# A fused attention and mixture-of-experts layer: first attention bodies with two banks more and another order of the front, last token tiles with the weights streamed

## The chip, the cores and the metric

The kernel runs on one core of a Trainium2 chip. The metric is the device time of one execution in microseconds (us); the time of a version is the median of its runs. A core has TensorE (PE, matrix products into eight banks of PSUM), VectorE (DVE), ScalarE (ACT), GpSimd (POOL) and SyncE (SP), which only issues transfers here. Each engine works through its own queue in order and waits on semaphores.

## The reference

For 32 sequences of 128 tokens with 256 features, one layer is computed in float32:

```python
x = x + tanh(g_xattn) * attention(layernorm(x), ctx, ctx, mask, bias)
x = x + tanh(g_ffn) * ffn(layernorm(x))

# attention: 16 heads of 16 features
scores = q @ k.T * 16 ** -0.5 + bias[head]      # 128 x 128 for each head, masked keys at -inf
out = softmax(scores) @ v @ o_w.T + o_b

# ffn: 2 shared experts for every token, and the best 2 of 8 by the router's logits
y = sum(f(x, e) for e in shared) + sum(w * f(x, e) for e, w in top_2(router(x)))
f(x, e) = (silu(x @ w1.T) * (x @ w3.T)) @ w2.T   # 256 -> 512 -> 256
```

## The kernel before

Every float32 operand of a product is split into a high and a low 16-bit part, and three products (high by high, low by high, high by low) stand for one. So nearly every operand passes ACT, which copies the high part ("..._high"), and then DVE or POOL, which subtracts for the low one ("..._low", `prob_low`).

**Attention.** A body handles one of 16 pairs of sequences (`NPAIR`), with software pipelining: body i computes the probabilities of pair i, the scores of pair i+1 whose row maxima DVE takes (`maxima`, `clamp`), the projections of pair i+2 (`AHEAD`), the output of pair i-1, and from body 3 on the router of pair i-3. For each of its eight groups of four heads PE makes `scores_t`, ACT takes the exponential and copies the bias of a later group into the bank (`set_bias`), POOL makes the low part, and PE multiplies by the values (`values`). The quotient by the sum is DVE's `normalise_heads(i, b)`, once for each half b of a body. From body 4 on, PE's slack is filled with shared experts (`fill_up_of`, `fill_down_of`). The order on each engine is written out by hand, and so are the waits.

The eight banks: psT takes all transposes (inputs, maxima, outputs, router rows), psP the projections, psC the results of `values` of both halves, psS the scores, psX[0] and psX[1] the transposed scores, psH and psY the fill. Since both halves write psC, `values(i, 4)` waits for `normalise_heads(i, 0)` (`on_ready`), and `values(i, 0)` for `normalise_heads(i-1, 1)`.

Ahead of body 0 comes a start, with loads, the first layernorm (`x_stats`, `ln_variances`, `take_roots` on ACT, `ln_scales`), projections and scores. The maxima reach row 127 of the stacked queries by a transposition on PE, a copy on ACT (`max_row`) and a transfer on SP (`max_row`, too); `scores_t(i, 0)` waits for it (`m_in`). The weights of the shared experts come as six chunks of 512 KB (`load_chunk`), each copied (`piece_high`) and subtracted (`piece_low`).

**Experts.** After the attention, "1" bodies finish the shared experts while DVE computes the routing, and POOL scatters the rows of tokens into slots sorted by expert. Then come 32 tiles of 256 slots ("E" bodies) and 7 tiles of 128 ("H" bodies, `HALF_TILES`); the expert of a tile, hence the address of its weights, is read into registers (`experts_at`). In both kinds the weights are the stationary operand of the first layer (`up`, `up_half`): its result has the hidden features on the partitions, as the second layer (`down`, `down_half`) needs them. ACT takes SiLU, DVE multiplies (`hidden`) and makes the low part; ACT scales by the gate (`copy_y`), and POOL adds the rows to the output by an indirect transfer. Of two tiles the later one's waits until the earlier one's has landed (`y_sent`).

## Time and profile before

| | |
|---|---|
| median of 3 runs | 910.17 us (907.85 to 911.09) |
| profiled execution, its own time | 907.15 us |
| its span, first to last instruction | 905.4 us |
| PE busy | 828.0 us, 91% |
| DVE busy | 559.9 us, 62% |
| ACT busy | 463.9 us, 51% |
| POOL busy | 416.8 us, 46% |
| chain that ended last | PE 72%, DVE 13%, issue 5%, DMA 4%, ACT 3% |

Busy times are for the whole span, whose stages differ much. A matmul's duration in a row reaches from its start to its modelled end and overlaps the next ones; what one costs in a series is the distance from one start to the next. The profiled execution lies 3.0 us below the median of the runs. The 1.7 us between span and time lie outside the instructions.

### The profile page before, as it was taken

The page shows a single profiled execution, that of the slowest core. Times are in us where ns is not written, and L with a number is a line of the kernel's source. Part 1 is how long each engine was busy: PE and PEld are TensorE (multiplying, and loading weights), DVE is VectorE, ACT ScalarE, POOL GpSimd, SP SyncE. Part 2 cuts the span into 40 slices and gives each one's busy share as a digit, 9 for nine tenths or more (in the row PEclk, how much of TensorE's full clock was granted, in tenths as well). Part 3 has the DMA queues.
Part 4 walks back from the last instruction along what each step waited for, and adds up shares of the span by engine and source line. Part 5 has one row for each costly group of instructions (what it writes and reads, how often), then busy time and mean ns, then how long its engine had stood idle before and what let it go on. Part 6 is the DMA issues. An engine that isn't in the chain of part 4 may idle for free.

```text
span 905.4 us, 24702 instructions
## 1 busy us (share of the span) xinstructions
PE 828.0 (91%) x9107; PEld 723.8 (80%) x9108; DVE 559.9 (62%) x1245; ACT 463.9 (51%) x881; POOL 416.8 (46%) x429
## 2 busy tenths in 40 slices
PE   4587789999999999988899999999999999999994
PEld 3365678878888888877788888899999989999973
DVE  7467877787777777766786556544444444444431
ACT  5377778888888888773233333323233233323320
POOL 6154555664656566652056774023443344334332
PEclk9788999999999999999999999999999999999998
DMA  6854244342434343122147866634433443343332
GB/s 202 206 147 126 49 107 108 108 107 61 108 107 108 96 108 86 49 60 97 33 142 240 261 219 204 223 62 70 69 54 64 70 60 62 65 70 55 52 48 24
DMA packets 72199, 94.81 MB, mean 105 GB/s; under 512 B 8720, under 2 KB 62576, under 8 KB 72112
## 3 DMA queue, kind: packets, MB, share of 16 engines
q1 hardware_dynamic: 51536, 59.62, 24.5%
q0 software_dynamic: 16096, 28.75, 15.3%
q10 hardware_dynamic: 4480, 5.24, 1.9%
q8 instruction: 60, 0.98, 0.5%
q14 instruction: 27, 0.22, 0.1%
HBM read 43.68 MB, written 37.13 MB: 89 GB/s over the span
## 4 chain that ended last, share of the span: by engine, by line
PE 72%; DVE 13%; issue 5%; DMA 4%; ACT 3%; SPq 2%; POOL 0%; ACTq 0%; DVEq 0%; POOLq 0%
PE bank L1484 9%; PE bank L1485 9%; PE bank L1486 9%; PE bank L1525 4%; PE bank L1527 4%; PE bank L1528 4%; PE bank L1108 4%; DVE arena L1661 3%; PE bank L1160 2%; PE bank L1453 2%; PE bank L1185 2%; PE bank L1289 2%; DMA arena<-xrows 2%; PE bank L1291 2%; PE bank L1290 2%
## 5 line engine op out<-in xcount | busy, mean ns | idle before, releaser
L1484 PE MATMUL bank<-arena 128*128 128x256 f16 x800 | 218.1, 273 | 0.0
L1485 PE MATMUL bank<-arena 128*128 128x256 f16 x800 | 218.1, 273 | 0.0
L1486 PE MATMUL bank<-arena 128*128 128x256 f16 x800 | 218.1, 273 | 0.0
L777 POOL DMA_INDIRECT out<-arena x71 | 110.7, 1559 | 232.3 <-ACT arena L1063 171.4
L655 POOL TENSOR_TENSOR arena<-arena 128x512 f16<-128x512 f32 x128 | 135.8, 1061 | 111.2 <-ACT arena L879 110.7
L1964 DVE TENSOR_TENSOR arena<-arena,bank 128x512 f32<-128x512 f32 x107 | 73.5, 687 | 159.9 <-PE bank L1486 137.5
L1075 ACT ACTIVATE arena<-bank 128x512 f32<-128x512 f32 x107 | 63.8, 597 | 192.1 <-PE bank L1486 183.3
L1661 DVE TENSOR_REDUCE arena<-bank 128x4 f32<-128x512 f32 x128 | 87.7, 687 | 68.6 <-PE bank L1160 68.1
L1525 PE MATMUL bank<-arena 128*128 (+1 forms) x400 | 109.1, 273 | 1.7 <-DVE arena L1966 1.7
L1527 PE MATMUL bank<-arena 128*128 (+1 forms) x400 | 109.0, 273 | 0.0
L1528 PE MATMUL bank<-arena 128*128 (+1 forms) x400 | 109.0, 273 | 0.0
L1485 PEld LDWEIGHTS bank<-arena 128*128 (+1 forms) x800 | 78.3, 98 | 9.1
L1486 PEld LDWEIGHTS bank<-arena 128*128 (+1 forms) x800 | 78.3, 98 | 9.1
L1484 PEld LDWEIGHTS bank<-arena 128*128 (+1 forms) x800 | 78.3, 98 | 8.7
L879 ACT ACTIVATE arena<-bank 128x512 f32<-128x512 f32 x128 | 75.2, 588 | 16.9 <-PE bank L1185 16.8
L869 ACT ACTIVATE bank<-arena 128x512 f32<-128x512 f32 x128 | 76.9, 601 | 4.0
L765 POOL DMA_INDIRECT xslots<-arena x64 | 68.4, 1069 | 19.1 <-issue 14.6
L1966 DVE TENSOR_TENSOR arena<-arena 128x512 f16<-128x512 f32 x107 | 74.1, 693 | 3.7
L1063 ACT ACTIVATE arena<-bank,arena 128x256 f32<-128x256 f32 x71 | 30.1, 470 | 89.4 <-PE bank L1528 70.0
L1289 PE MATMUL bank<-arena 128*128 128x256 f16 x224 | 61.8, 276 | 1.6 <-DVE arena L1727 1.6
L1946 DVE TENSOR_TENSOR arena<-bank,arena 128x512 f16<-128x512 f32 (+1 forms) x48 | 31.3, 652 | 51.6 <-ACT arena L1049 51.4
L663 POOL TENSOR_TENSOR arena<-arena 128x256 f16<-128x256 f32 x56 | 34.4, 615 | 61.1 <-DVE arena L1727 61.1
(215 smaller groups left out, 2065.2 us busy)
## 6 DMA issues: line engine op xcount, KB each, us to landing
arena<-arena SPq DMA_DIRECT2D x96, 128.0 KB, 3.6
stage<-wall SPq DMA_DIRECT2D x22, 512.0 KB, 4.2
xslots<-pad_row POOLq DMA_DIRECT2D x10, 1040.0 KB, 5.5
arena<-xslots SPq DMA_DIRECT2D x32, 260.0 KB, 3.3
arena<-xrows SPq DMA_DIRECT2D x25, 256.0 KB, 4.3
arena<-ctxT SPq DMA_DIRECT2D x16, 256.0 KB, 3.1
xrows<-arena SPq DMA_DIRECT2D x16, 256.0 KB, 3.1
arena<-wall SPq DMA_DIRECT2D x8, 512.0 KB, 4.6
```

Source lines behind the costliest of these rows:

```text
L655: G.tensor_tensor(flat(prob_lo[n % 4]), flat(prob[n % 4]), words_high(flat(prob[n % 4])), ALU.subtract).then_inc(prob_lo_ready, 1)
L777: G.indirect_dma_start(out, bass.IndirectOffsetOnAxis(ap=tile_id[:, t, w:w + 1], axis=0), ysb[p][:, w, :], None, compute_op=ALU.add).then_ ...
L869: A.activation(psX[n % 2][:, :], bt_f[:, bass.ts(n % NQ, 512)], ACT.Copy).then_inc(bias_set, 1)
L879: A.activation(flat(prob[n % 4]), psX[n % 2][:, :], ACT.Exp).then_inc(prob_ready, 1)
L1289: mm(o, hi, a_h[:, c, :], start=(c == 0), stop=False)
L1484: mm(o, hi, xh[1 + p][:, c, :], start=(c == 0), stop=False)
L1485: mm(o, hi, xl[1 + p][:, c, :], start=False, stop=False)
L1486: last = mm(o, lo, xh[1 + p][:, c, :], start=False, stop=(c == C - 1))
L1525: mm(o, hi[:, rows_of], w_hi, start=(first and t == 0 and m == 0), stop=False, skip_group_check=True)
L1527: mm(o, hi[:, rows_of], w_lo, start=False, stop=False, skip_group_check=True)
L1528: last = mm(o, hlo[q][:, rows_of], w_hi, start=False, stop=(last_unit and m == 1), skip_group_check=True)
L1661: V.tensor_reduce(mx[:, b, bass.ts(k, QUAD)], bank_s(8 * i + 4 * b + k)[:, :].rearrange("p (h t) -> p h t", h=QUAD), AX.X, ALU.max).then_i ...
```

## The change

**Two banks more.** For bodies 0 to 3 (`EARLY = 4`) `values` of the second half writes psY, and the outputs of pairs 0 to 2 are transposed into psH. psC and psY are then each used once a body, and the waits become those of one body earlier. The fill, which has psH and psY from body 4 on, waits for that.

**The order of the front.** The transfers of five late constants go from behind `stack_queries(1)` to ahead of the mask. `max_row(0, 0)` comes earlier on ACT (ahead of the wait for those constants) and on SP. DVE takes the first maxima ahead of `q_low(1)` and `ln_scales(3, 4, 4)`. The shared experts' chunks are split in bodies 1 to 4 (`PIECES_IN`: 0, 1, 2 and 3, 4 and 5), where it was two in each of bodies 0 to 2. Rows 24 to 31 get their first variances at the end of body 5, where it was body 6. In the last two bodies the router stands behind a `fill_down_of`.

**Half tiles.** In the H bodies the tokens are stationary and the weights stream, 512 columns at a time: 12 matmuls where there were 48. The product's hidden features are then on the free axis, so four transposes on PE (`transpose_hidden`) and a copy on ACT (`copy_hidden`) are added; `hidden_low` and `down_half` come one body later.

The diff, cut to its core:

```diff
+PIECES_IN = ((), (0,), (1,), (2, 3), (4, 5)) + ((),) * 12
...
+        EARLY = 4
+
+        def bank_pv(i, b):
+            return psY if i < EARLY and b else psC
+
+        def bank_out(n):
+            return psH if n + 1 < EARLY else psT
...
             const_rows_of(0)
+            for dst, src in ((obr, ob.partition_broadcast(P)), (graw[:, 0:1], g_att.partition_broadcast(P)),
+                             (graw[:, 1:2], g_ffn.partition_broadcast(P)),
+                             (rw_f[:, :, :], rw.rearrange("(c p) e -> p c e", p=P)), (ebr[:, :], eb.partition_broadcast(P))):
+                sp.dma_start(dst, src).then_inc(late_const_in, 16)
...
+            max_row(0, 0)
...
             const_rows_of(2)
-            max_row(0, 0)
-            load_chunk(0)
-            load_chunk(1)
...
-                if i < 2:
-                    load_chunk(2 * i + 2)
-                    load_chunk(2 * i + 3)
+                for w in PIECES_IN[i + 1]:
+                    load_chunk(w)
...
             queries_high(1)
-            weights_high(3)
-            act.wait_ge(late_const_in, 16 * LATE_CONSTS)
-            A.activation(rwh[:, :, :], rw_f[:, :, :], ACT.Copy).then_inc(setup_act, 1)
             max_row(0, 0)
-            A.activation(gates[:, :], graw[:, :], ACT.Tanh).then_inc(setup_act, 1)
-            load_x(3)
             set_bias(0, 0)
             set_bias(0, 1)
+            act.wait_ge(late_const_in, 16 * LATE_CONSTS)
+            A.activation(gates[:, :], graw[:, :], ACT.Tanh).then_inc(setup_act, 1)
+            A.activation(rwh[:, :, :], rw_f[:, :, :], ACT.Copy).then_inc(setup_act, 1)
             normalise(2)
             context_high(2)
+            weights_high(3)
...
-                    load_x(4 + i)
+                    load_x(3 + 2 * i)
...
-                if i < 3:
-                    piece_high(2 * i)
+                if PIECES_IN[i]:
+                    piece_high(PIECES_IN[i][0])
...
+                if i == 0:
+                    load_x(4)
...
-                if i < 3:
-                    piece_high(2 * i + 1)
+                if len(PIECES_IN[i]) > 1:
+                    piece_high(PIECES_IN[i][1])
...
+            def copy_hidden(h):
+                act.wait_ge(ht_mm, h + 1)
+                q = (UH + h) % 2
+                A.activation(hid[q], pb[2 + 2 * q][:, :], ACT.Copy).then_inc(ht_set, 1)
...
+                    if sect == "H" and prev == "H":
+                        copy_hidden(r - RH - 1)
+                        if r - RH >= 2:
+                            copy_y(r - 2 - RE, p, (r - 2 - RE) // 2)
+                    elif prev == "E" and (j == 0 or sect == "H"):
...
-                elif i >= 2:
+                elif i > EARLY:
...
-                if k == 0 and (i or b):
+                if k == 0 and i > EARLY or i == EARLY and n == 4:
                     pe.wait_ge(on_ready, 2 * i + b)
+                elif k == 0 and i:
+                    pe.wait_ge(on_ready, 2 * i - 1 + b)
+                elif n == 4:
+                    pe.wait_ge(ql_ready, 2 * AHEAD)
...
-                    o = psC[:, hh * (HD + 1):(hh + 1) * (HD + 1)]
+                    o = bank_pv(i, b)[:, hh * (HD + 1):(hh + 1) * (HD + 1)]
...
+                elif n + 1 < EARLY:
+                    pe.wait_ge(onl_ready, n)
...
-                    pe.wait_ge(stage_hi, SHARED_CHUNKS)
-                    pe.wait_ge(stage_lo, SHARED_CHUNKS)
+                    pe.wait_ge(onl_ready, EARLY - 1)
+                if u in (0, 4):
+                    pe.wait_ge(stage_lo, 2 if u == 0 else 5)
...
+                if u == 0:
+                    pe.wait_ge(on_ready, 2 * EARLY)
+                if u in (0, 4):
+                    pe.wait_ge(stage_lo, 3 if u == 0 else SHARED_CHUNKS)
...
-                if r >= 0:
+                if r >= 0 and j < NPAIR:
                     router(r, psT)
                 if fill:
                     fill_down_of(fill[2])
+                if r >= 0 and j >= NPAIR:
+                    router(r, psT)
...
+                if u - UH >= 2:
+                    pe.wait_ge(ht_set, u - UH - 1)
                 for j, done in ((0, h1_mm), (1, h3_mm)):
-                    for m in range(KC):
-                        for c in range(C):
-                            col = j * 2 * CHUNK + c * HID + m * P
-                            hi = wparts[:, bass.ds(at + col, P)]
-                            lo = wparts[:, bass.ds(at + (col + CHUNK), P)]
-                            o = pb[2 + 2 * q + j][:, bass.ts(m, P)]
-                            mm(o, hi, xh[1 + p][:, c, 0:P], start=(c == 0), stop=False)
-                            mm(o, hi, xl[1 + p][:, c, 0:P], start=False, stop=False)
-                            last = mm(o, lo, xh[1 + p][:, c, 0:P], start=False, stop=(c == C - 1))
+                    o = pb[2 + 2 * q + j][:, :]
+                    for c in range(C):
+                        col = j * 2 * CHUNK + c * HID
+                        hi, lo = wparts[:, bass.ds(at + col, HID)], wparts[:, bass.ds(at + (col + CHUNK), HID)]
+                        mm(o, xh[1 + p][:, c, 0:P], hi, start=(c == 0), stop=False)
+                        mm(o, xl[1 + p][:, c, 0:P], hi, start=False, stop=False)
+                        last = mm(o, xh[1 + p][:, c, 0:P], lo, start=False, stop=(c == C - 1))
...
+            def transpose_hidden(h):
+                u, q = UH + h, (UH + h) % 2
+                pe.wait_ge(hid_ready, u + 1)
+                for m in range(KC):
+                    last = nc.tensor.transpose(pb[2 + 2 * q][:, bass.ts(m, P)], hid[q][:, bass.ts(m, P)], ident[:, :])
+                last.then_inc(ht_mm, 1)
...
+                        transpose_hidden(r - RH - 1)
+                        if r - RH >= 2:
+                            wait_y_bank(r - 2)
+                            down_half(u - 2, j, p, at_of[-1] if p != first_p else at_of[-2])
...
+            transpose_hidden(HALF_TILES - 1)
+            for n in (2, 1):
+                wait_y_bank(RTOT - n)
+                down_half(UTOT - n, (UTOT - n) % 2, (RTOT - n) % 2, at_of[(SLOT_TILES - n) % 2 - (2 if n == 2 and SLOT_TILES % 2 else 0)])
...
             ln_variances(4, 4, scale2)
-            q_low(1)
-            ln_scales(3, 4, 4)
-            weights_low(3)
             for k in range(NQ):
                 maxima(0, 0, k)
             clamp(0, 0)
+            q_low(1)
+            ln_scales(3, 4, 4)
             for k in range(NQ - 1):
                 maxima(0, 1, k)
+            weights_low(3)
             dve.wait_ge(setup_act, 2)
...
-                if i < 3:
-                    piece_low(2 * i + 1)
+                for k in PIECES_IN[i][0:1]:
+                    piece_low(k)
...
+                for k in PIECES_IN[i][1:2]:
+                    piece_low(k)
...
+                if i % 2 == 0 or i == 5:
+                    dve.wait_ge(stats_done, LATE_ROWS[min(i + 1, 6)] + 2 * i)
...
-                if i == 6:
+                if i == 5:
...
+            def hidden_low(u, q):
+                if known(u) and u >= UH:
+                    dve.wait_ge(ht_set, u - UH + 1)
+                else:
+                    dve.wait_ge(hid_ready, u + 1)
...
+                    if sect == "H" and prev == "H":
+                        hidden_low(u - 1, 1 - j)
```

**What moves on the engines.** On SP, this stands before in the start between the second chunk of the transposed bias (bias_t) and the constants of the third stack. ctxT is the context, the three rows of 16x8x512 stack the queries of pair 1, ob, g_att, g_ffn, rw and eb are the late constants, and arena 1x16x128 is `max_row`:

```order
L467 DMA arena<-bias_t 128x1024
L475 DMA arena<-ctxT 128x2x256
L503 DMA arena<-arena 16x8x512 x3
L539 DMA arena<-ob 128x256
L539 DMA graw<-g_att 128x1
L539 DMA graw<-g_ffn 128x1
L539 DMA rw_f<-rw 128x2x8
L539 DMA ebr<-eb 128x8
L484 DMA arena<-arena 1x16x256 x2
L507 DMA arena<-arena 1x16x128
```

And this after, from the first chunk of bias_t on:

```order
L480 DMA arena<-bias_t 128x1024
L497 DMA arena<-arena 1x16x256 x2
L508 DMA arena<-arena 16x8x512 x3
L510 DMA arena<-m_scr 1x16x256
L480 DMA arena<-bias_t 128x1024
L488 DMA arena<-ctxT 128x2x256
L520 DMA arena<-arena 1x16x128
L516 DMA arena<-arena 16x8x512 x3
L497 DMA arena<-arena 1x16x256 x2
L520 DMA arena<-arena 1x16x128
```

The five late constants are gone from here to a place ahead of the mask's transfer, the row of maxima (L520) stands directly behind the context, and no chunk of weights (wall) follows.

On DVE, before, from the last variances of the start (mean, ln_tmp, var_eps) to the first maxima; L1644 is `q_low(1)`, L1627 and L1628 `ln_scales`, L1745 `weights_low(3)`, L1661 `maxima`:

```order
L1622 TENSOR_SCALAR var_eps<-ln_tmp 128x4
L1644 SCALAR_TENSOR_TENSOR arena<-bank,arena 128x256 x2
L1627 RECIPROCAL rstd<-std 128x4
L1628 SCALAR_TENSOR_TENSOR nmr<-mean,rstd 128x4
L1745 TENSOR_TENSOR arena<-stage,arena 128x512
L1661 TENSOR_REDUCE arena<-bank 128x4 x4
L1668 TENSOR_SCALAR arena<-arena 128x16
L1661 TENSOR_REDUCE arena<-bank 128x4 x3
```

After, where L1712 is `maxima`, L1719 `clamp`, L1695 `q_low(1)`:

```order
L1673 TENSOR_SCALAR var_eps<-ln_tmp 128x4
L1712 TENSOR_REDUCE arena<-bank 128x4 x4
L1719 TENSOR_SCALAR arena<-arena 128x16
L1695 SCALAR_TENSOR_TENSOR arena<-bank,arena 128x256 x2
L1678 RECIPROCAL rstd<-std 128x4
L1679 SCALAR_TENSOR_TENSOR nmr<-mean,rstd 128x4
L1712 TENSOR_REDUCE arena<-bank 128x4 x3
```

The four maxima and the clamp have come ahead of four rows (five with `weights_low(3)`).

On PE, in a half tile, before: the end of `up_half` (L1499 to L1501) and the start of `down_half` (L1510 to L1512); ISA is the sequencer's computation of an address:

```order
L1499 MATMUL bank<-arena 128x128
L1500 MATMUL bank<-arena 128x128
L1501 ISA
L1501 MATMUL bank<-arena 128x128
L1510 ISA
L1510 MATMUL bank<-arena 128x256
L1511 ISA
L1511 MATMUL bank<-arena 128x256
L1512 MATMUL bank<-arena 128x256
L1510 ISA
L1510 MATMUL bank<-arena 128x256
```

After, with `up_half` (L1538 to L1540), the four transposes (L1547) and `down_half` (L1556 to L1558), which is that of the tile before the transposed one:

```order
L1540 MATMUL bank<-arena 128x512
L1538 ISA
L1538 MATMUL bank<-arena 128x512
L1539 MATMUL bank<-arena 128x512
L1540 ISA
L1540 MATMUL bank<-arena 128x512
L1547 MATMUL bank<-ident,arena 128x128 x4
L1556 ISA
L1556 MATMUL bank<-arena 128x256
L1557 ISA
L1557 MATMUL bank<-arena 128x256
```

Each group of three matmuls now has 512 columns where it had 128, and a tile has four such groups where it had sixteen.

## Rows read from the trace of the kernel before

**Rows 1.** The page: TensorE busy, and its granted clock in 40 slices.

```profile
PE 828.0 (91%) x9107; PEld 723.8 (80%) x9108; DVE 559.9 (62%) x1245; ACT 463.9 (51%) x881; POOL 416.8 (46%) x429
...
PEclk9788999999999999999999999999999999999998
```

**Rows 2.** Stretches: length, busy us of each engine, granted clock, DMA share, GB/s.

```profile
25.00:50.00 25.00, 15.67 (x127) 11.14 (x125) 11.05 (x23) 11.27 (x24) 5.82 (x16) 0.76 0.78 200
64.50:88.80 24.30, 19.01 (x236) 14.81 (x233) 16.74 (x35) 18.77 (x35) 10.80 (x11) 0.86 0.44 114
600.00:700.00 100.00, 100.00 (x918) 90.17 (x916) 45.76 (x96) 30.41 (x61) 37.77 (x24) 1.00 0.40 64
```

**Rows 3.** Timeline, body 0: start us, us, engine, line, operation [idle before <-releaser].

```profile
30.19 0.17 DVE L1668 TENSOR_SCALAR arena<-arena 128x16 f32<-128x16 f32 x1
...
35.63 0.21 ACT L949 ACTIVATE rwh<-rw_f 128x16 f16<-128x16 f32 x1 [9.42 <-DMA ebr<-eb]
...
36.02 0.53 SPq L507 DMA_DIRECT2D arena<-arena  x1
...
41.62 0.61 PE L1185 MATMUL bank<-arena 128*128 128x128 f16 x4 [6.08 <-DMA arena<-arena]
...
42.27 0.60 ACT L879 ACTIVATE arena<-bank 128x512 f32<-128x512 f32 x1 [1.73 <-PE bank L1185]
```

**Rows 4.** Timeline of VectorE ahead of the first body.

```profile
27.39 1.28 DVE L1661 TENSOR_REDUCE arena<-bank 128x4 f32<-128x512 f32 x2
```

**Rows 5.** Timeline of TensorE: where the first bodies wait for VectorE.

```profile
57.82 0.20 PE L1201 MATMUL bank<-arena 128*128 128x17 f16 x1 [2.66 <-DVE arena L1680]
...
103.05 0.18 PE L1201 MATMUL bank<-arena 128*128 128x17 f16 x1 [1.10 <-DVE arena L1680]
```

**Rows 6.** Stretches of the front at the lower clock, columns as in rows 2.

```profile
41.00:47.00 6.00, 5.38 (x32) 4.21 (x33) 2.47 (x5) 2.88 (x5) 4.23 (x15) 0.50 0.85 271
58.00:64.00 6.00, 5.95 (x55) 4.43 (x53) 4.41 (x14) 1.80 (x3) 3.69 (x3) 0.50 0.58 160
```

**Rows 7.** Timeline of ScalarE: first exponential of bodies 1 and 4.

```profile
64.51 0.59 ACT L879 ACTIVATE arena<-bank 128x512 f32<-128x512 f32 x1
...
130.78 0.60 ACT L879 ACTIVATE arena<-bank 128x512 f32<-128x512 f32 x1 [0.49 <-PE bank L1185]
```

**Rows 8.** Timeline of VectorE in body 0.

```profile
59.21 0.69 DVE L1661 TENSOR_REDUCE arena<-bank 128x4 f32<-128x512 f32 x1 [1.12 <-PE bank L1160]
...
60.16 1.21 DVE L1606 TENSOR_TENSOR arena<-stage,arena 128x1024 f16<-128x1024 f32 x1
```

**Rows 9.** Timeline of TensorE at the ends of bodies 4 and 6.

```profile
152.76 0.21 PE L1263 MATMUL bank<-rwh,arena 128*128 128x8 f16 x2 [0.18 <-DVE arena L1710]
...
204.11 1.11 PE L1101 MATMUL bank<-ident,arena 128*128 128x128 f32 x4 [1.84 <-DVE arena L1714]
```

**Rows 10.** VectorE at the second and the last half tile.

```profile
860.38 0.69 DVE L1964 TENSOR_TENSOR arena<-arena,bank 128x512 f32<-128x512 f32 x1 [2.03 <-PE bank L1501]
...
890.48 0.69 DVE L1964 TENSOR_TENSOR arena<-arena,bank 128x512 f32<-128x512 f32 x1 [4.60 <-PE bank L1501]
```

**Rows 11.** TensorE: down and transposes of a full tile; up of a half tile.

```profile
846.50 0.27 PE L1525 MATMUL bank<-arena 128*128 x1
...
847.81 0.38 PE L1453 MATMUL bank<-ident,arena 128*128 128x128 f32 x2
848.03 0.27 PE L1484 MATMUL bank<-arena 128*128 128x256 f16 x1
...
886.17 0.23 PE L1499 MATMUL bank<-arena 128*128 128x128 f16 x1 [0.48 <-issue]
...
886.42 0.23 PE L1499 MATMUL bank<-arena 128*128 128x128 f16 x1
```

**Rows 12.** GpSimd: the last two scatters.

```profile
892.77 1.55 POOL L777 DMA_INDIRECT out<-arena  x1 [4.74 <-ACT arena L1063]
897.38 1.55 POOL L777 DMA_INDIRECT out<-arena  x1 [3.06 <-DMA out<-arena]
```

62 lines of the change are left out of this document (29 added, 33 removed).

## The prediction

> **What bounds the kernel now.** The page comes first: PE is busy for 828.0 of 905.4 us, every other engine for 62% of the span or less [rows 1]. The granted clock in its last row is below full almost only at the left edge. So there are two questions: where does PE wait, and where does it run without being at its peak?
>
> The stretches answer the first. From 25 to 50 us PE is busy for 15.67 of 25 us at a mean clock of 0.76; from 600 to 700 us it is busy for 100.00 of 100 us [rows 2]. The middle can only get shorter by less PE work, and the change takes none from it. What can be had lies in the first 130 us, and in the half tiles behind 852 us.
>
> The timeline then shows three kinds of loss in the front. First, body 0 starts at 41.62 after PE has waited 6.08 us for a transfer. That is the row of maxima, issued at 36.02; its maxima were clamped at 30.19, but ACT stood until 35.63 at the late constants, 9.42 us, with the copy of the maxima behind [rows 3]. Second, in bodies 0 to 2 PE waits for `normalise_heads` in the middle of a body, three times from 2.66 down to 1.10 us [rows 5]. Third, two stretches of 6 us in body 0 have a granted clock of 0.50, so 1.2 of 2.4 GHz, and both lie behind or at such waits [rows 6].
>
> For the half tiles I read DVE's multiplication, once a tile. From the second to the seventh there are 30.10 us for five tiles, 6.02 us each [rows 10]. PE's records say why: in `up_half` three matmuls take 0.25 us, 83 ns each, and a wait of 0.48 us ahead of one is put down to issue [rows 11].
>
> **The start: -7.3 us.** DVE now takes the four maxima right behind the variances, without 0.9 us of `q_low(1)`, and the scores limit it. Before, the first maxima began at 27.39 [rows 4]; I let them begin at 25.3 and the clamp end at 28.6 (two pairs of 0.69 us, each waiting a little for PE). ACT copies at once, and SP issues at 29.3 instead of 36.02. The transfer needed 5.6 us (36.02 to 41.62), with a large load of x on the queues that is now issued later; I take 4 to 5, so 33.3 to 34.3. PE has its own projection and three groups of scores to do until about 34. ACT has two copies to psX (1.2), the table load and tanh (1.5), a normalisation (1.1), two copies (1.2) and the values (0.6) behind 29.3, which ends at 34.9. So the first exponential falls at 34.9 instead of 42.27 [rows 3]. Bounds: -5, if the transfer lands as slowly and the constants hold up the mask; -8. The five constants' issues, 3.9 us on SP, go into a time in which SP waits for DVE.
>
> **Body 0: -5.0.** It took 22.24 us, from 42.27 to 64.51 [rows 3, 7]. With psY for the second half PE needn't wait for the normalisation of the first. DVE's next maxima stood at 59.21 after an idle 1.12 us; a piece of 1.12 us net (1.21 in the row) ahead of it is gone as well [rows 8]. Together with PE's own work in between, DVE gets there at 56.6, 2.6 us earlier. Behind it PE projected for 2.9 us at the lower clock; at the full one 1.45 less, which I take since the wait ahead of it is gone. The first stretch, 41 to 47, may remain: 0 to -2.8, I take -0.9, since PE still comes from a start with gaps. Bounds -2.6 to -6.9.
>
> **Bodies 1 and 2: -3.0 and -2.1.** Each loses its two waits for `normalise_heads`. Body 1 gets 1.1 us at its first, and 1.4 at its second with the piece that moved; 0.5 for the clock. Body 2 gets 0.7 and 1.4. I leave out the clock there: DVE's queue at the end of these bodies (residual, statistics, one piece, variances) is as long as before and becomes the limit. Bounds -1.5 to -5.5, and -1.0 to -3.5.
>
> **Bodies 3 and 4: +2.1.** Four pieces land here that used to be in bodies 0 to 2, 1.12 us each on DVE and about 1.0 on ACT. They stand ahead of `rows_low`, for which PE's router waits at the end of a body; in body 4 that wait was only 0.18 us [rows 9]. So body 4 gets +1.6 (2.24 less 0.6 of DVE's idle time ahead). Body 3 loses 1.75 us of waits like body 2 and gets 2.24, so +0.5. Bounds 0 to +4.5. What is late next is the transposition of the next pair, behind the same PE queue.
>
> **Body 7: -2.2.** At 204.11 PE had waited 1.84 us for the logits, which DVE delivers behind two sets of variances at the end of body 6 [rows 9]. One set now goes to body 5. The clock after such a wait adds the rest; 0 to -3. **Bodies 14 and 15: -0.7**, a filler ahead of the router; 0 to -1.4. Sum of the front: -7.3 - 5.0 - 3.0 - 2.1 + 2.1 - 2.2 - 0.7 = -18.2.
>
> **Half tiles: -5.3.** Prices: 12 matmuls of 256 columns take 1.31 us (846.50 to 847.81), so 109 ns each and, by columns, 218 ns for 512; a float32 transposition 0.11 us (two in 847.81 to 848.03) [rows 11]. A tile is then 12 x 0.218 = 2.6 for `up_half`, 0.44 for the four transposes, 1.31 for `down_half`, 0.22 for the rows: 4.6 us, where it was 6.02. Only about 45 instructions with addresses stay, so issue no longer limits. ACT's copy (0.6) lies beside PE's next work, because `down_half` comes a tile later. But the scatters are a chain of their own: the last two started 4.61 us apart, and the second waited 3.06 us for the first one's landing [rows 12]. A tile cannot be shorter than that. From the first scatter of a half tile, at about 864.8, six more steps of 4.55 lead to 892.1 for the last, instead of 897.38. That is -5.3. Bounds: -2 (a wait in the new, longer hand-over of each tile) to -6.
>
> **A rule against it.** The rows give 83 ns for a matmul of 128 columns in `up_half` [rows 11]. The Trainium skill, TensorE: Matmul & The Clock Gate, section "Wait — 56ns, not 53.3ns?", says that at the full clock matmuls start N / 2.4 GHz plus 2.5 ns apart, 55.6 ns at 128 columns and 215.7 ns at 512. By that an `up_half` had 48 x 55.6 = 2.67 us and gets 12 x 215.7 = 2.59: streaming would save nothing, and the transposes would come on top. The same section gives a bound by the sequencer of about 62 ns each, still below the row.
>
> **The sum.** -18.2 - 5.3 = -23.5. Against the profiled execution's own time, 907.15 us, that is 883.7. The median of the runs was 3.0 us above that execution; I add not quite half of it, 885.
>
> **Rivals.**
> - *The next wait takes over in the front.* In body 1 DVE was busy for 16.74 and ACT for 18.77 of 24.3 us [rows 2], and I make it 21.3. If each body meets an ACT or DVE queue 1.5 us earlier than I think, and the transfer lands late, the front gives 10 instead of 18: 893. For it: that leaves them 2 to 4 us. Against: the waits that vanish are on DVE's own path too.
> - *The clock stays up.* If the lower clock goes with the waits, both stretches of body 0 save 3 us each at most, later ones together 4: 5 to 7 us beyond my sum, 878. For it: each stretch stands at a wait. Against: the start keeps its gaps.
> - *Streaming saves nothing.* If the half tiles' matmuls are limited by columns, 128 of them take half of the 109 ns for 256, 55 ns, and 48 matmuls 2.6 us, as long as 12 of 512. Then only the transposes come, 0.44 us in each of seven tiles: +3 instead of -5.3, so 893. This is the page's rule above. Against: 83 ns in the records [rows 11].
> - *Slower.* The pieces at the ends of bodies 3 and 4 make PE wait up to 2.2 us each, and behind such waits the clock was 0.50 for 6 us. If the bodies with fill fell into it, each us there would cost half a us of PE's path. It takes 47 us at 0.50 to eat 23.5; two stretches of 6 cost only 6. At 60 us: 914 in the median. Against: in the bodies with fill the last row of the page shows a clock of 0.9 and full, no longer stretch at half [rows 1].
>
> **How the numbers follow.** My forecast, 879 to 890: 0.52. The next wait in the front: 0.23. The clock stays up: 0.13. Streaming saves nothing: 0.05. Slower: 0.04. That the gains cancel to within 0.3%, what a measurement of this kernel tells from no change: 0.03. The range reaches to the first two rivals: 877 to 895. Faster 0.93, same 0.03, slower 0.04.
>
> **What would show it.** Body 0's first exponential at 35 (34 to 37); 17 us to the next body's first one, then about 21 and 18; no wait for `normalise_heads` in the first four bodies; PE's router waiting 1 to 2 us at the end of body 4; no wait near the old 204; DVE's multiplications in the last tiles 4.6 apart, and the last scatters waiting for the landing. The prediction is wrong if the start gives less than 5, if bodies 3 and 4 give back more than 5, or if the half tiles stay above 5.2 us.

## The result and the profile after

The changed kernel takes 894.48 us in the median of 4 runs (891.25 to 902.53), the kernel before 909.13 in the runs beside it: ratio 0.9861, 95% interval 0.9814 to 0.9908. That is 1.4% faster. Forecast were 885, so 2.8%; the range (877 to 895) just holds the time, but only half of the gain came. The profiled execution took 893.87 us with a span of 892.1, against 907.15 before, so 13.3 us less where the sum had 23.5.

The page of the changed kernel, the rows that answer to [rows 1]:

```profile
PE 816.0 (91%) x8883; PEld 710.4 (80%) x8884; DVE 561.0 (63%) x1245; ACT 467.5 (52%) x888; POOL 414.1 (46%) x429
...
PEclk9989999999999999999999999999999999999997
```

TensorE is as dense as before, and a slice with a clock below 0.9 is left only in the front and at the very end. So I read where each body begins, by ScalarE's first exponential (timeline of ScalarE, as in [rows 3, 7]); here bodies 0, 1, 3 and 4:

```profile
34.40 0.59 ACT L889 ACTIVATE arena<-bank 128x512 f32<-128x512 f32 x1
...
58.01 0.60 ACT L889 ACTIVATE arena<-bank 128x512 f32<-128x512 f32 x1 [1.74 <-PE bank L1208]
...
96.72 0.59 ACT L889 ACTIVATE arena<-bank 128x512 f32<-128x512 f32 x1
...
122.05 0.60 ACT L889 ACTIVATE arena<-bank 128x512 f32<-128x512 f32 x1 [3.12 <-PE bank L1208]
```

The steps that the forecast priced, read this way, in us:

| step | before | after | difference | forecast |
|---|---|---|---|---|
| start of body 0 | 42.27 | 34.40 | -7.9 | -7.3 |
| body 0 | 22.24 | 23.61 | +1.4 | -5.0 |
| body 1 | 24.27 | 20.71 | -3.6 | -3.0 |
| body 2 | 20.49 | 18.00 | -2.5 | -2.1 |
| body 3 | 21.51 | 25.33 | +3.8 | +0.5 |
| body 4 | 23.38 | 27.06 | +3.7 | +1.6 |
| body 7 | 26.48 | 24.17 | -2.3 | -2.2 |
| body 14 | 20.44 | 19.79 | -0.7 | -0.7 with 15 |
| body 15 to the end | 516.4 | 511.1 | -5.3 | -5.3, all of it half tiles |

The start and bodies 1, 2 and 7 came as forecast. Bodies 0, 3 and 4 together add 8.9 us where -2.9 was forecast, 11.8 us apart, more than the whole miss of 10.2. (The last line agrees by accident, as the first experiment shows.)

**Body 0.** The changed kernel's timeline of all queues; the issue of the second megabyte of x on ScalarE's queue, the context, the row of maxima, and what waited for them:

```profile
47.17 0.43 ACTq L800 DMA_DIRECT2D xs<-x  x1
...
47.27 0.53 SPq L488 DMA_DIRECT2D arena<-ctxT  x1
...
50.13 0.74 SPq L520 DMA_DIRECT2D arena<-arena  x1
...
52.86 0.63 ACT L824 ACTIVATE arena<-arena 128x512 f16<-128x512 f32 x1 [4.89 <-DMA arena<-ctxT]
...
57.58 0.40 PE L1208 MATMUL bank<-arena 128*128 128x128 f16 x4 [2.40 <-DMA arena<-arena]
```

The row is 4 KB. Its issue to TensorE's go-on is 7.45 us; the list of transfers has 2.1 us from issue to landing in the median of 32 such rows:

```profile
arena<-arena SPq DMA_DIRECT2D x32, 4.0 KB, 2.1
```

Two megabytes of x moved. The forecast's "large load of x" is the first: it was issued at 35.64, 0.4 us ahead of the first row, and now goes out behind the first exponential, at 35.03. There it has the place of the second one, which stood at 42.90, 5 us ahead of the next row, and now follows the sixth exponential. I asked what the move of the first spares the first row. What the second then stands ahead of, I did not ask. The second loss lies 20 us earlier: VectorE's setup block stands ahead of the maxima that TensorE wants.

```profile
34.05 1.23 DVE L1796 TENSOR_TENSOR arena<-stage,arena 128x512 f16<-128x512 f32 x1 [1.03 <-ACT arena L814]
...
36.16 0.68 DVE L1712 TENSOR_REDUCE arena<-bank 128x4 f32<-128x512 f32 x1
...
36.98 0.38 PE L1181 MATMUL bank<-arena,ident 128*128 128x512 f16 x1 [2.20 <-DVE arena L1712]
```

Between the eight exponentials of body 0 the gaps were 2.20, 4.09, 2.12, 2.80, 1.16, 2.77, 2.23, 4.87 us, and are 1.63, 4.97, 2.12, 2.27, 1.16, 6.85, 1.14, 3.47. So 3.6 us were won, 2.5 of them in the last two gaps where the second bank acts; 0.9 went at VectorE's block and 4.1 at ScalarE's wait for the context.

**Bodies 3 and 4.** TensorE's waits, and the clock behind the first (columns as in [rows 2]):

```profile
101.53 0.38 PE L1181 MATMUL bank<-arena,ident 128*128 128x512 f16 x1 [2.82 <-DVE arena L1712]
...
121.32 0.20 PE L1294 MATMUL bank<-rwh,arena 128*128 128x8 f16 x2 [3.02 <-DVE arena L1761]
...
147.72 0.21 PE L1294 MATMUL bank<-rwh,arena 128*128 128x8 f16 x2 [2.12 <-DVE arena L1761]
```

```profile
102.20:106.00 3.80, 3.80 (x37) 3.02 (x35) 1.45 (x5) 2.81 (x8) 1.14 (x2) 0.55 0.03 5
```

The kernel before had the first of these waits too, and its clock stayed at 1.00 behind it:

```profile
112.54 0.38 PE L1158 MATMUL bank<-arena,ident 128*128 128x512 f16 x1 [1.87 <-DVE arena L1661]
```

```profile
112.50:118.50 6.00, 5.63 (x74) 4.78 (x75) 4.77 (x14) 5.91 (x12) 2.08 (x2) 1.00 0.02 3
```

My reading of this, tested below: VectorE's queue at the end of body 2 is about as long as before, body 2 is 2.5 us shorter, so the queue now reaches further into body 3.

### The profile page after: what moved, and what is told of

It reads as the page before. It is cut to its first block, busy times and chain, and to the rows that moved or that the text cites. A ratio compares the mean times of both kernels' runs of the same rounds, so it can differ in the third digit from the quotient of the medians.

```text
span 892.1 us, 24101 instructions
## 1 busy us (share of the span) xinstructions
PE 816.0 (91%) x8883; PEld 710.4 (80%) x8884; DVE 561.0 (63%) x1245; ACT 467.5 (52%) x888; POOL 414.1 (46%) x429
## 4 chain that ended last, share of the span: by engine, by line
PE 69%; DVE 11%; issue 6%; ACT 6%; DMA 5%; POOL 2%; SPq 1%; ACTq 0%; DVEq 0%; POOLq 0%
PE bank L1522 9%; PE bank L1523 9%; PE bank L1524 9%; PE bank L1571 5%; PE bank L1573 5%; PE bank L1574 5%; PE bank L1131 3%; DVE arena L1712 2%; PE bank L1491 2%; PE bank L1183 2%; DMA arena<-xrows 2%; PE bank L1208 2%; PE bank L1321 2%; PE bank L1322 2%; PE bank L1323 2%
## 5 line engine op out<-in xcount | busy, mean ns | idle before, releaser
L665 POOL TENSOR_TENSOR arena<-arena 128x512 f16<-128x512 f32 x128 | 133.0, 1041 | 107.4 <-ACT arena L889 106.9
L1712 DVE TENSOR_REDUCE arena<-bank 128x4 f32<-128x512 f32 x128 | 87.8, 688 | 65.1 <-PE bank L1183 64.4
```

The source lines that it names most:

```text
L665: G.tensor_tensor(flat(prob_lo[n % 4]), flat(prob[n % 4]), words_high(flat(prob[n % 4])), ALU.subtract).then_inc(prob_lo_ready, 1)
L1712: V.tensor_reduce(mx[:, b, bass.ts(k, QUAD)], bank_s(8 * i + 4 * b + k)[:, :].rearrange("p (h t) -> p h t", h=QUAD), AX.X, ALU.max).then_i ...
```

## The experiments

The median of the kernel before, over the runs that the ratios use, moved between 904.7 and 909.1 us from one set of runs to the next, so times are compared by the ratio to it. Most effects here are smaller than the intervals of the ratios; those are read in the trace, from one execution each, by the same body lengths. How much a body differs without a reason in the edit can be read from the table: body 0 took 22.0 to 24.2 us in the four kernels that have it as the changed kernel does (changed, pieces_behind, variances_later, memsets_later), and body 3 took 25.3 to 26.4 in the seven whose edits leave VectorE's work in bodies 2 and 3 alone. A difference of 1 to 2 us in one body of one trace is therefore weak evidence by itself; the waits and the landings of single transfers are stronger.

| kernel | start | body 0 | 1 | 2 | 3 | 4 | sum 0-4 | ratio (95%) |
|---|---|---|---|---|---|---|---|---|
| before | 42.3 | 22.2 | 24.3 | 20.5 | 21.5 | 23.4 | 111.9 | |
| changed | 34.4 | 23.6 | 20.7 | 18.0 | 25.3 | 27.1 | 114.7 | 0.986 (0.981-0.991) |
| half_only | 42.3 | 22.0 | 24.1 | 20.4 | 21.5 | 23.4 | 111.4 | 0.995 (0.993-0.998) |
| banks_only | 42.0 | 19.4 | 20.0 | 19.0 | 25.8 | 23.4 | 107.5 | 1.001 (0.998-1.003) |
| x_early | 35.0 | 20.3 | 19.5 | 18.2 | 25.7 | 27.2 | 110.8 | 0.986 (0.981-0.991) |
| dve_late | 35.7 | 22.9 | 20.7 | 18.0 | 25.3 | 27.1 | 114.0 | 0.987 (0.983-0.992) |
| x_and_dve | 34.2 | 23.4 | 19.5 | 18.2 | 26.2 | 26.9 | 114.1 | 0.987 (0.983-0.991) |
| x_halves | 35.5 | 21.1 | 21.0 | 18.0 | 26.4 | 26.8 | 113.3 | 0.988 (0.982-0.993) |
| halves_and_dve | 41.6 | 21.1 | 19.5 | 18.2 | 26.3 | 26.8 | 111.9 | 0.987 (0.982-0.993) |
| pieces_behind | 41.0 | 24.2 | 20.9 | 18.0 | 22.9 | 29.3 | 115.4 | 0.988 (0.985-0.992) |
| pieces_back | 33.9 | 23.2 | 19.5 | 19.3 | 24.8 | 23.5 | 110.1 | 0.985 (0.979-0.992) |
| pieces_flat | 33.4 | 24.8 | 19.6 | 18.2 | 26.3 | 24.4 | 113.3 | 0.985 (0.978-0.991) |
| variances_later | 35.1 | 23.9 | 20.8 | 18.0 | 24.0 | 26.8 | 113.5 | 0.985 (0.981-0.990) |
| memsets_later | 34.4 | 22.0 | 20.9 | 18.0 | 26.4 | 26.8 | 114.2 | 0.987 (0.981-0.993) |

**Half tiles alone.** The kernel before with `up_half` streaming its weights, the transposes, and `down_half` one tile later; nothing else of the change.

> The kernel before with the half tiles' change alone: tiles of 128 tokens with the weights streamed, front and banks as before. Theory 1 (the two traces' stretch from body 15's first exponential to the end differ by 5.3 us, all of it from the half tiles): 909.1 - 5.3 = 903.8 us, ratio 0.994, and DVE's multiplications in the last tiles 4.6 us apart. Theory 2 (the matmuls were limited by columns, and the 5.3 us come from another part): the same time or up to 3 us more, 909 to 912.

Measured: 0.9954 (0.9925 to 0.9984), some 4.2 us. The scatters of the last full tile and of the half tiles, in this kernel:

```profile
860.53 1.55 POOL L779 DMA_INDIRECT out<-arena  x1 [0.30 <-issue]
866.94 1.55 POOL L779 DMA_INDIRECT out<-arena  x1 [4.86 <-ACT arena L1065]
...
894.66 1.55 POOL L779 DMA_INDIRECT out<-arena  x1 [2.99 <-DMA out<-arena]
```

In the kernel before:

```profile
859.75 1.55 POOL L777 DMA_INDIRECT out<-arena  x1 [0.30 <-issue]
864.28 1.55 POOL L777 DMA_INDIRECT out<-arena  x1 [2.98 <-DMA out<-arena]
```

and in the changed one:

```profile
850.05 1.55 POOL L787 DMA_INDIRECT out<-arena  x1 [0.30 <-issue]
856.45 1.55 POOL L787 DMA_INDIRECT out<-arena  x1 [4.86 <-ACT arena L1074]
...
884.09 1.55 POOL L787 DMA_INDIRECT out<-arena  x1 [2.92 <-DMA out<-arena]
```

From the last scatter of the full tiles to the very last, that is to 897.38, 894.66 and 884.09: 37.63 us before [rows 12], 34.13 here, 34.04 in the changed kernel. Another 0.5 lies in the last full tile (6.74 us between its scatter and the one ahead, now 6.2). So the half tiles give 4.0 to 4.1 us, not 5.3: the six steps are 4.6 us as forecast, but the first of them starts 6.4 us behind the full tile instead of 4.5, since `down_half` comes one tile later. The rest of the 5.3 lies elsewhere: in the changed kernel the first scatter of the dispatch behind body 15 comes 1.5 us earlier relative to body 15 than before, here 0.01 us later. In `banks_only` it is 0.02 us later, so neither the banks nor the half tiles make that part; what is left for it is the new order at the end of the bodies. The stretch between dispatch and the tiles moves by itself: from that first scatter to the first one into the output it is 144.38 us before, 144.68 in the changed kernel and 146.15 in `half_only`, which has nothing new there. So this trace, from body 15 to the end, is only 2.2 us shorter than that of the kernel before, and in the changed kernel the 5.3 are 4.1 and 1.5 less 0.3.

**Banks alone.** The kernel before with `bank_pv` and `bank_out` and their waits.

> The kernel before with the two banks alone (the second half of a body's values and the transposed outputs of bodies 0 to 3 in banks of their own), order, loads and half tiles as before. Forecast's theory (PE's waits for normalise_heads are path): the waits of 2.66 to 1.10 us in bodies 0 to 2 go, body 0 shorter by 2.6, body 1 by 2.5, body 2 by 1.8, together some 7 us, about 900. Rival (DVE, freed of nothing, is met a little later): the waits go, but others of maxima or q_low take 0.8 to 1.5 us in each body, together 3 us or less, about 904.

In the trace bodies 0, 1 and 2 are 2.8, 4.3 and 1.5 us shorter, and body 3, in which nothing but banks differs, is 4.3 longer. Its two waits:

```profile
101.30 0.39 PE L1168 MATMUL bank<-arena,ident 128*128 128x512 f16 x1 [1.04 <-DVE arena L1682]
...
105.07 0.59 PE L1168 MATMUL bank<-arena,ident 128*128 128x512 f16 x1 [2.20 <-DVE arena L1682]
```

```profile
104.50:110.00 5.50, 4.93 (x37) 3.60 (x38) 2.65 (x7) 3.57 (x7) 1.04 (x1) 0.50 0.01 3
```

So half of what three bodies win is taken back in the fourth, at VectorE's queue and then at a clock of 0.50, without one piece having been moved there. That is neither theory as written: the waits go, and the repayment comes in a lump. The medians show nothing of the 4.4 us that are left in the sum (ratio 1.0005); the profiled execution was the second fastest of ten. Why the others are slower stays open, and so does whether the banks alone gain anything.

**The megabyte earlier.**

```
 exponential(i, 1)
+if i == 0:
+    load_x(4)
 max_row(i, 1)
...
 exponential(i, 5)
-if i == 0:
-    load_x(4)
```

> The changed kernel with one move: the load of x(4), 1 MB on ACT's queue, is issued behind the exponential (0,1) instead of behind (0,5), so some 4 us after the first exponential instead of 13 us. In the changed kernel ACT's set_bias chain waited 4.89 us for the context transfer and PE 2.40 us for the row of maxima that was issued at 50.13 and landed in 7.4 us. Theory 1 (both transfers are small ones that stand behind the megabyte on the queues): both waits go, body 0 is 23.6 - 4 to 5 = 18.6 to 19.6 us, and the kernel 3 to 5 us shorter, about 890 us. Theory 2 (DVE's queue limits body 0, the transfers only seem late): body 0 stays at 23 us or more, the time within 1 us of the changed kernel's 894.5.

Body 0 is 3.4 us shorter and TensorE's 2.40 us wait is gone; ScalarE still waits 2.59 for the context. The row, between 46 and 60 us, in the changed kernel and here (KB, us from issue to landing):

```profile
arena<-arena SPq DMA_DIRECT2D x1, 4.0 KB, 7.4
```

```profile
arena<-arena SPq DMA_DIRECT2D x1, 4.0 KB, 3.1
```

So the transfer mattered, as theory 1 has it, but less: body 0 is 20.3 us and not 18.6 to 19.6, and the ratio to the kernel before, 0.986, is that of the changed kernel.

**VectorE's setup block behind the first maxima.** `weights_low(3)`, the wait, `obr` and `rwl` move into body 0, behind `clamp(0, 1)`.

> The changed kernel with weights_low(3), the wait for ACT's setup, the product of obr and the lower word of the router's weights moved on DVE from ahead of body 0 to behind the maxima and the clamp of its first group. In the changed kernel PE waited 2.20 us at 36.98 for DVE's maxima, and the granted clock was 0.50 from 38 to 41. Theory 1 (the block ahead of the maxima is what is late): the 2.20 us wait goes and the half clock behind it too, body 0 shorter by 2 to 4 us, about 891 us. Theory 2 (something later in the body, the transfers of ACT's and SP's queues, ends the body whatever is won here): the wait at 37 goes, but the next first exponential falls at 58 as before, within 1 us of 894.5.

The 2.20 us wait at 37 goes. The half clock does not: it stands from 35 to 38 instead of 38 to 41, behind a wait of 2.01 us for the first row. Body 0 is only 0.7 shorter and began 1.3 later, so the next one begins at 58.6 instead of 58.0: theory 2. The row of maxima waits longer instead:

```profile
57.97 0.61 PE L1208 MATMUL bank<-arena 128*128 128x128 f16 x4 [4.59 <-DMA arena<-arena]
```

The two late things had lain beside each other: what is won ahead of the row is waited for at it.

**Both.**

> The changed kernel with the two edits of body 0 together: x(4) issued behind the exponential (0,1), and DVE's setup block behind the first maxima. Alone the first took body 0 from 23.61 to 20.26 us and left a wait of 2.47 us for DVE's maxima at 37.6; the second took that wait away and left one of 4.59 us for the row of maxima. Theory (both waits were in series on PE's path, and these two are what the forecast of 17.2 us for body 0 had missed): body 0 is 17 to 18.5 us, the kernel 888 to 890. Rival (with the DVE block moved, the maxima of the next row come later and take it back): body 0 at 19.5 to 21.

A miss of the theory: body 0 at 23.4. The earlier megabyte now stands ahead of the second row of body 0, issued at 39.94:

```profile
47.04 0.61 PE L1208 MATMUL bank<-arena 128*128 128x128 f16 x4 [3.33 <-DMA arena<-arena]
```

Behind this wait the clock is 0.50 for 9 us. In `x_early` this row landed in 3.1 us and made nobody wait, but in all four combinations below that have the earlier megabyte it did too, by 1.79 to 3.50 us. So the earlier place mostly exchanges one row for another, and the 3.4 us of `x_early` can't be counted on.

**Half a megabyte.** `X_CUTS` gets a cut at 20: rows 16 to 20 are loaded where the megabyte was, 20 to 24 at the start of body 1, 24 to 32 in body 2.

> The changed kernel with the load of 1 MB that it issues at 47.2 us cut in two: 0.5 MB (rows 16 to 20) stay there, 0.5 MB (20 to 24) go to the place of the next load in body 1, and that one (24 to 32) into body 2. Theory (the row of maxima is late by what is queued ahead of it): from issue to PE's go-on the row takes 5 to 6 us instead of 7.45, PE's wait of 2.40 goes to under 0.7, ACT's wait of 4.89 for the context to 2 or less, body 0 from 23.61 to 20.5 to 21.5. Rival (the row is slow for another reason, such as all that SP issues itself at that time): 7 us or more as before, body 0 above 22.5.

TensorE's wait for the row is gone, ScalarE's for the context fell from 4.89 to 1.99, body 0 is 2.5 us shorter. From issue to landing the row takes 4.8 us instead of 7.4: at the same place in the program the delay falls with the size of the load ahead, as the theory has it. (This body also began 1.1 us later; the next one begins at 56.6, where the three kernels with an unchanged body 0 and no late start have 56.4 to 59.0, and `x_early` 55.3. The time shows no gain.) With VectorE's block moved as well:

> The same halves, and DVE's setup block behind the first maxima of body 0. Alone the block's move took PE's wait of 2.20 us away and left 4.59 us for the row. Theory (two waits in series, and nothing else behind them): body 0 at 18 to 19.5 us, near the forecast's 17.2; the kernel at 889 to 891. Rival (the freed time is met by the next wait of DVE or of a transfer): 21 or more.

Body 0 stays at 21.1, so the rival: the row makes TensorE wait 1.31 us again, and 1.47 is lost at the transposed maxima. Over all kernels, from a row's issue to the go-on of a TensorE that waited for it: 5.9 to 8.5 us where a megabyte was issued 1.5 to 4.3 us ahead (fourteen traces), 5.6 where it was issued 0.4 us ahead (three), 5.7 and 6.6 behind half a megabyte (two), 3.5 to 5.1 for the first row of body 0, which has half a megabyte of the bias some 3.5 us ahead on its own queue (eight). These are only the rows that were waited for; the one in `x_early`, 4.0 us behind a megabyte, landed in 3.1. So the load ahead is the cause of the delay, its distance counts beside its size, and half of it buys only a part.

**The pieces.** First `piece_low` behind `rows_low` and the last filler:

> The changed kernel with both piece_low of a body on DVE behind rows_low and the last filler, instead of one ahead of the transposition and one ahead of rows_low. In the changed kernel PE's router waited 3.02 us at the end of body 3 and 2.12 at the end of body 4, with a clock of 0.50 for 4 us behind the first. Theory 1 (the pieces' place is the cost): these waits go, bodies 3 and 4 (25.3 and 27.1 us) are shorter by 4 to 6 us together, about 889.5 us. Theory 2 (DVE's total work in these bodies is the limit): the wait moves to the maxima or the transposition at the start of the next body, bodies 3 and 4 together stay above 51 us, within 1.5 us of 894.5.

Theory 1 fell. Body 3 is 2.4 us shorter, bodies 4 and 5 are 2.3 and 3.9 longer: TensorE now waits 3.09 and 3.40 us for the logits at the starts of the next bodies. VectorE's work is what lasts, not its place. (This execution took 905.2 us, 9 more than the median of its kernel. It began body 0 at 41.0, see the end; that its bodies compare with the others' is assumed.) Then back to where they were, `PIECES_IN = ((0, 1), (2, 3), (4, 5))`:

> The changed kernel with the six pieces back in bodies 0, 1 and 2, two in each, as before the change (their two first chunks loaded ahead of body 0); all else as changed. In the changed kernel bodies 3 and 4 took 25.33 and 27.06 us, before it 21.51 and 23.38. Theory 1 (the moved pieces are what makes bodies 3 and 4 long): both fall to 20 to 21.5 and 23.4, together 8 to 9 us less, and bodies 0 to 2 get longer by 1 to 1.5 for each piece more than now (two, one and one): 4 to 6 us; net 2 to 5 us shorter, about 891. Theory 2 (the length of body 3 comes from two sets of variances at its start): body 3 stays at 24 or more.

Body 4 is at 23.5, as before the change, body 2 pays 1.3 us, and body 3 stays at 24.8 with no piece in it: theory 2 for body 3, theory 1 for body 4.

```profile
101.58 0.38 PE L1183 MATMUL bank<-arena,ident 128*128 128x512 f16 x1 [3.85 <-DVE arena L1714]
```

And spread, `((0,), (1,), (2, 3), (4,), (5,))`:

> The changed kernel with the pieces laid out (0), (1), (2, 3), (4), (5) in bodies 0 to 4 instead of none, (0), (1), (2, 3), (4, 5): body 2, the shortest with 18.0 us, takes two, bodies 3 and 4 one each. Theory 1 (each piece beyond the first in bodies 3 and 4 costs its DVE time and what PE's clock loses behind the wait): body 3 to 22.5, body 4 to 24.5, so -5.5; body 0 +0.5, body 2 +1.5; about 891. Theory 2 (total DVE work of the front decides, its place does not): the sum of bodies 0 to 4 stays at 114.7 within 1 us, and the time at 894.

Body 4 fell to 24.4 as expected, body 3 did not (26.3; it was 22.5 in theory 1), since two pieces in body 2 lengthen the queue into it: the first gap of body 3 is 6.5 us in the six traces that have the new order, two pieces in body 2 and the variances where the change has them; with one piece it is 5.4 to 5.5. From the gaps between exponentials of body 3 in these traces a piece has two prices. The first in a body costs ScalarE's path 0.95 us (gap 3.28 with it, 2.33 without), and at the end of the body the router is 0.8 to 1.7 us later for one, 1.8 to 2.1 for two.

**The queue at the start of body 3.** Both sets of variances of body 2 move behind `normalise_heads(2, 1)` of body 3, their roots on ScalarE behind `keys_high`.

> The changed kernel with one block moved: both sets of variances from the end of body 2 on DVE go into body 3 behind normalise_heads, where DVE then stood idle for 2.28 us, and their two roots on ACT from ahead of xn_high to ahead of the third exponential of body 3. In every kernel with the two banks so far, body 3 took 22.9 to 26.3 us (before: 21.51), whether it held pieces or not; at its start PE waited 2.2 to 3.85 us for DVE's maxima, and the clock was 0.50 for 4 to 6 us behind. Theory (DVE's queue from the end of body 2 is what body 3 waits for, and the lower clock comes behind that wait): the wait of 2.82 us goes to under 0.8, the clock stays full in the first half of body 3, and body 3 is shorter by 3 to 4 us, 21.5 to 22.3 of 25.33; 891 us. Rival (DVE has that much work anyway): the wait moves to k_low or the transposition in the middle of body 3, which stays above 24.

The wait goes and the clock stays full for the first 22 us of body 3, as the theory says, but the body is only 1.3 us shorter. First TensorE's wait of 2.82, now:

```profile
98.17 0.39 PE L1182 MATMUL bank<-arena,ident 128*128 128x512 f16 x1 [0.43 <-DVE arena L1713]
```

And ScalarE's timeline at the roots' new place:

```profile
102.84 1.28 ACT L905 ACT_TABLE_LOAD   x1
104.14 0.30 ACT L905 ACTIVATE std<-var_eps 128x8 f32<-128x8 f32 x2
104.46 1.28 ACT L889 ACT_TABLE_LOAD   x1
105.75 0.60 ACT L889 ACTIVATE arena<-bank 128x512 f32<-128x512 f32 x1
```

Two table loads and the roots take 2.9 us, ahead of an exponential that is waited for. In the changed kernel they lay beside TensorE's wait for VectorE. Again one loss had covered another. Both halves of this come again in the two combinations with this edit, `best` and `best_and_memsets`: the first gap of body 3 is 2.0 to 2.8 us instead of 5.5, the second 6.0 to 8.8 instead of 3.0. Their bodies 3 took 25.6 and 21.7 us, so what the edit is worth in all is not shown.

**Combinations.** x(4) earlier, the block moved and the pieces spread:

> All together: x(4) issued earlier, DVE's setup block behind the first maxima of body 0, pieces laid out (0), (1), (2, 3), (4), (5). If the gains add (3.3 of the earlier transfer as measured, 0.5 of the block, 3 to 4 of the pieces), bodies 0 to 4 take 107 us instead of 114.7 and the kernel about 887. If what is won in one place is waited for in the next, 110 to 112 us and 890 to 892.

0.9851 (0.9806 to 0.9897), sum of the bodies 112.1: the second case. Then x(4) earlier, pieces back, variances later:

> The changed kernel with three edits: x(4) issued earlier, the pieces back in bodies 0 to 2, the variances of body 2 behind normalise_heads of body 3. Bodies 0 to 4 take 110.1 us with the pieces back alone; less 3.3 for x(4) and 3 for the variances that is 104 us and a kernel of about 884. If DVE's queue in bodies 0 to 2, with two pieces each, is the limit once the transfer is out of the way: 108 to 110 us, and 888 to 890.

0.9792 (0.9751 to 0.9832), 889.1 us, with a sum of 113.5 in its trace, which is of an execution of 892.4 us. The same without the variances:

> The changed kernel with x(4) issued earlier and the pieces back in bodies 0 to 2, the variances left where the change has them. With all three edits bodies 0 to 4 took 113.5 us, with the pieces back alone 110.1. If the variances' place behind normalise_heads cost the difference (ACT's roots with two table loads, 2.9 us, then stand ahead of an exponential for which nothing else is waited): 107 to 109 us and about 886. If the early x(4) beside two pieces in each body is what costs: 111 to 113.5, and 888 to 890.

0.9873 (0.9843 to 0.9903), sum 112.3; 3.00 us of waiting for the second row of body 0. The halves with the pieces back:

> The halves with the six pieces back in bodies 0 to 2, as a candidate for a kernel better than the change. Pieces back alone: 110.1 us for bodies 0 to 4 (23.16, 19.47, 19.26, 24.76, 23.47), with a wait of 4.30 us for the row. Less 2 to 3 of that: 107 to 108 us, and a kernel of 887 to 888, ratio to before 0.979. If chunks of 0.5 MB that SP loads for the pieces take the place of the half: no gain over 891.

0.9866 (0.9814 to 0.9918), sum 110.8, no gain over the pieces back alone.

**The late starts.** `pool.wait_ge(ln_var, 2)` ahead of POOL's memsets of `KS[1]`:

> The changed kernel with one wait more: POOL holds its row of memsets (10 us of them from 11.7) until DVE has finished the second set of variances. Theory (DVE's small instruction with one input waits for POOL's memsets and is let in only at a seam between two): the instruction takes under 0.3 us, the first exponential falls at 32.8 to 33.5 instead of 34.4, never at 41, the time falls by about 1 us and the slowest of the runs more. Rival (POOL's row then ends 2.5 us later and meets the next set of variances at 23.5): that set takes 1 us or more, the first exponential stays at 34 to 35.

The small instruction took 0.17 us again, yet the first exponential stayed at 34.35: the 1.3 us saved there are covered. That is the rival's number but not its way, since the same instruction of the next set took 0.17 us as well (at 25.17). With the pieces back, and with the three edits of the best kernel:

> The pieces back in bodies 0 to 2, and POOL's memsets behind the second set of variances. Pieces back alone gave 891.1 us and 0.9851. If the start's gain reaches the end: 889.5 to 890.5, ratio 0.983, and no run above 895. If body 0's wait for the row of maxima swallows it: 891.

> The three edits of the best kernel so far (ratio 0.9792, 889.1 us: x(4) earlier, pieces back, variances of body 2 later) and POOL's memsets behind the second set of variances. If the start's 1 us and the late starts go: ratio 0.977 to 0.979. If its lead over the kernel with the pieces back alone was chance: 0.983 to 0.985.

0.9836 (0.9779 to 0.9894), 890.7 us; and 0.9814 (0.975 to 0.9877), 888.2 us, with 108.8 us for bodies 0 to 4, the shortest of all kernels with the new order. The kernel with the three edits and its sister have the two lowest medians, 5 to 6 us below the changed kernel's. Their intervals touch its own, and they were picked from eighteen kernels tried, so that they beat it is likely and not shown; that they beat the kernel before is.

## Why the prediction was only half right

The steps that failed are the sums of bodies 0, 3 and 4, 11.8 us together; of its own signs of being wrong, "bodies 3 and 4 give back more than 5" came, with 7.5.

**The start, -7.3: right** (-7.9). The first row was issued at 29.25, as worked out (29.3), and used at 33.28. In two traces of the same order the start gave only 0.6 and 1.3 us, for a reason that the forecast does not have (last section).

**Body 0, -5.0: wrong** (+1.4), and the largest miss. The bank's part was right: forecast 2.6, and the last two gaps are 2.5 us shorter, in `banks_only` body 0 is 2.8 shorter. What failed is that the sum has no term for the second megabyte of x: the sentence on the later issue of a large load counts only what the first row is spared. The second one stood 5 us ahead of a row, which landed in 1.7; now it stands 3 us ahead of one, which takes 7.4, and 0.1 ahead of the context. It costs about 2.5 (`x_halves`) to 3.4 us (`x_early`) of this body, each from one trace. The setup block of VectorE, left where it was while body 0 came 7.9 us earlier, is another part, 0.9 us by the gap; moving it alone gained nothing. And the 2.35 us for a clock that stays up came only in part: from 38 to 41 and from 51.6 to 54.6 us it is at 0.50.

**Bodies 1 and 2, -3.0 and -2.1: right** (-3.6, -2.5).

**Body 3, +0.5: wrong** (+3.8). The sum stopped at the edge of each body. I wrote for bodies 1 and 2 that VectorE's queue at their end is as long as before and becomes the limit, and did not carry that to body 3, where the queue is longest. By gaps: the start of the body +1.9 (0.9 of waiting, 1.0 at the lower clock), the piece on ScalarE and what follows +1.4, the two pieces ahead of the router +1.8, the bank -1.2. `banks_only` shows the first part without pieces, `pieces_back` without any piece in body 3, and `variances_later` takes the wait at its start and the low clock behind it away.

**Body 4, +1.6: wrong size** (+3.7). The last gap, with the router's wait, is 1.9 longer, near the forecast. Missing were ScalarE's 0.96 for the first piece, which the sum named and priced at nothing, and 1.4 at the start, where the clock is 0.50 behind the router's wait of body 3; other gaps give 0.6 back. `pieces_back` takes all of it away (23.5).

**Body 7, -2.2: right** (-2.3). **Bodies 14 and 15, -0.7: too small**, -0.65 and -1.5.

**Half tiles, -5.3: mis-sized**, 4.0 to 4.1. The limit by the landing of the scatters was right, in the step (4.6 us) and in the end. TensorE is through with its last tile at 878 and the last scatter starts at 884.09. The hand-over of the first tile, 1.9 us longer, was sized at 0.5.

**The rivals.** What came is "the next wait takes over in the front", given 0.23 and 893 us: DVE's and the transfers' queues were met earlier, and the front up to body 15 gave 8.0 instead of 18.2. "Streaming saves nothing" fell with `half_only`. A tile's twelve matmuls of 512 columns took 2.59 us (864.84 to 867.43 in the changed kernel), 216 ns each; that agrees with the Trainium skill, TensorE: Matmul & The Clock Gate, section "Wait — 56ns, not 53.3ns?". Its 55.6 ns for 128 columns did not hold for the old `up_half`, where three take 250 ns, 83 each [rows 11], and the run a gain. Between the two rows shown there stand

```profile
886.24 0.22 PE L1500 MATMUL bank<-arena 128*128 128x128 f16 x1
886.30 0.23 PE L1501 MATMUL bank<-arena 128*128 128x128 f16 x1
```

so the three start 60 to 70 ns apart, and the next group 120 ns behind the third. "The clock stays up" did not come: the changed kernel has stretches at 0.50 in bodies 0, 1, 3 and 4.

## What to carry to other kernels

When a transfer is moved, list the small ones that are issued within 4 us behind it and who waits for them: a TensorE that waited for 4 KB behind 1 MB went on 5.9 to 8.5 us after the issue here, behind half a megabyte in the start 3.5 to 5.1, and over the whole kernel such a row lands in 2.1 in the median. When a body becomes shorter, carry the other engines' queues over its edge into the next one; the gain of three bodies was half repaid in the fourth. And test suspected waits together as well as alone: twice here (VectorE's block and the row, VectorE's queue and the roots) a wait that was removed had covered another.

## What the runs showed that I had not expected

In 2 of the 14 traces that have the new order and POOL's memsets where the change has them, body 0 begins at 41.0 and 41.6 us, in the others between 33.4 and 35.7. The difference is one VectorE instruction on 128x2 elements, in `halves_and_dve`:

```profile
13.85 7.93 DVE L1671 TENSOR_SCALAR mean<-mean 128x2 f32<-128x2 f32 x1
...
21.83 0.16 DVE L1672 SCALAR_TENSOR_TENSOR ln_tmp<-ln_tmp 128x2 f32<-128x2 f32 x1
```

and POOL's last two memsets of its row in the same execution:

```profile
18.20 3.55 POOL L729 MEMSET arena<- 128x2048 f32 x2
```

It ends within 0.1 us of the last memset (21.75). In the changed kernel's own trace it takes 1.51 us, to the seam between two memsets at 15.22, and in the kernel before 0.51:

```profile
13.78 1.51 DVE L1671 TENSOR_SCALAR mean<-mean 128x2 f32<-128x2 f32 x1
```

```profile
15.09 0.51 DVE L1620 TENSOR_SCALAR mean<-mean 128x2 f32<-128x2 f32 x1
```

So VectorE waits for POOL, and usually gets in at a seam; in two executions it missed every seam of the row. With the memsets held back until this instruction is done it takes 0.17 us. The Trainium skill, SBUF — State Buffer, section "SBUF: two separate sides", says that a GpSimd instruction and a VectorE instruction in a 2-port performance mode, or with two inputs in SBUF beside a GpSimd one that reads SBUF, share a pair of ports as an exclusive lock held for the whole instruction, so that the other is blocked. The traces agree in that VectorE goes on at the end of a memset, and show that the wait can outlast several; in which mode this instruction of one input runs, none of them shows. None of the three kernels with the memsets held back started late, but with 2 of 14 before them that proves nothing.
